# Attention with exponentials added in sets of three tiles, a ring of four tiles, and the context normalised in place

## The edit

The sets of tiles that are added before one product with ones are (0, 1, 2), (3, 4, 5) and (6, 7) instead of four sets of two. The products stand at steps 5, 8 and 10 (8 and 10 are steps 0 and 2 of the next pair). The ring has four tiles instead of three. `cnorm` and `rsum` are no longer buffers of their own but the two halves of `o_sb`, so that the waits of the copies change with them. The norm stands in step 7 ahead of that step's add, and the reciprocal in step 5 instead of 4.

```diff
@@ -420,18 +420,19 @@
     CC = S // HALF
     STACK = 3 * HN
     SLOTS3 = 3
-    RING = 3
+    RING = 4
     BANKS = 3
     TILES = 2 * QT * CC
     MOVES = 12
     GROUPS = 2 * CC
-    SETS = [(0, 1), (2, 3), (4, 5), (6, 7)]
-    SUMS_AT = (3, 5, 7, 9)
+    SETS = [(0, 1, 2), (3, 4, 5), (6, 7)]
+    SUMS_AT = (5, 8, 10)
     ADDED = [kt for tiles in SETS for kt in tiles[1:]]
     ADDS = len(ADDED)
-    NORM_AFTER = 6
+    NORM_AT = 7
+    INVERSE_AT = 5
     UNITS = [(hd, qt) for qt in range(QT) for hd in range(2)]
@@ -487,8 +488,7 @@
         mrow = sb("mrow", [4 * QT, P])
         o_sb = sb("o_sb", [P, 2, HALF])
         srec = sb("srec", [P, GROUPS * HALF // P])
-        rsum = sb("rsum", [P, HALF])
-        cnorm = sb("cnorm", [P, HALF])
+        cnorm, rsum = o_sb[:, 0], o_sb[:, 1]
         ps_s = [ctx.enter_context(nc.psum_tensor(f"ps_s{n}", [P, HALF], F32)) for n in range(BANKS)]
         ps_t = [ctx.enter_context(nc.psum_tensor(f"ps_t{n}", [P, HALF], F32)) for n in range(BANKS)]
         ps_o = ctx.enter_context(nc.psum_tensor("ps_o", [P, 2, HALF], F32))
@@ -570,7 +570,7 @@
                 for g in range(GROUPS):
                     cc, hd = g // 2, g % 2
                     eng.dma_start(ctx_t[HN * u:HN * (u + 1), hd, cc * HALF:(cc + 1) * HALF],
-                                  cnorm[HN * g:HN * (g + 1), :]).then_inc(s_cst, 16)
+                                  cnorm[HN * g:HN * (g + 1)]).then_inc(s_cst, 16)
             load_w(1)
             moves(0)
@@ -607,7 +607,7 @@
                     eng.wait_ge(s_iv, 16 * u)
                     ge(eng, s_cn, u - 1)
                     for g in range(GROUPS):
-                        eng.dma_start(rsum[HN * g:HN * (g + 1), :], inv_d[g:g + 1, :].to_broadcast([HN, HALF]))\
+                        eng.dma_start(rsum[HN * g:HN * (g + 1)], inv_d[g:g + 1, :].to_broadcast([HN, HALF]))\
                             .then_inc(s_rb, 16)
                 if u + 1 < PAIRS:
                     move_mrow(u + 1)
@@ -645,8 +645,7 @@
             def norm(u):
                 eng.wait_ge(s_rb, 16 * GROUPS * (u + 1))
                 eng.wait_ge(s_oc, u + 1)
-                ge(eng, s_cst, 16 * GROUPS * u)
-                eng.tensor_tensor(cnorm[:], o_sb[:, 0], rsum[:], ALU.mult).then_inc(s_cn, 1)
+                eng.tensor_tensor(cnorm, cnorm, rsum, ALU.mult).then_inc(s_cn, 1)
             split_w(1)
             eng.wait_ge(s_ph, 2)
@@ -659,10 +658,10 @@
                 for kt in range(QT):
                     if kt == 1 and u + 4 < PAIRS:
                         split_w(u + 4)
+                    if kt == NORM_AT and u >= 1:
+                        norm(u - 1)
                     if kt in ADDED and not (u == PAIRS - 1 and kt in SETS[-1]):
                         add(u, kt)
-                    if kt == NORM_AFTER and u >= 1:
-                        norm(u - 1)
         @block.tensor
         def _(eng):
@@ -792,12 +791,12 @@
             def copy_context(u):
                 eng.wait_ge(s_pv, QT * (u + 1))
-                ge(eng, s_cn, u)
+                ge(eng, s_cst, 16 * GROUPS * u)
                 eng.activation(o_sb[:, 0], ps_o[:, 0], ACT.Copy).then_inc(s_oc, 1)
             def copy_sums(u):
                 eng.wait_ge(s_on, len(SETS) * (u + 1))
-                ge(eng, s_sd, 16 * u)
+                ge(eng, s_cn, u)
                 eng.activation(o_sb[:, 1], ps_o[:, 1], ACT.Copy).then_inc(s_os, 1)
             for u in range(3):
@@ -884,7 +883,7 @@
                         maximum(w, m)
                         if m == TILES - 1:
                             pack_maxima(w)
-                    if kt == 4 and u >= 1:
+                    if kt == INVERSE_AT and u >= 1:
                         inverse(u - 1)
                     if kt in PROJ_AT and u + 3 < PAIRS:
                         low_part(u + 3, PROJ_AT.index(kt))
@@ -899,9 +898,9 @@
             eng.wait_ge(s_on, len(SETS) * PAIRS)
             eng.wait_ge(s_cn, PAIRS - 1)
             eng.wait_ge(s_cst, 16 * GROUPS * (PAIRS - 1))
-            eng.reciprocal(rsum[:], ps_o[:, 1]).then_inc(s_rs, 1)
+            eng.reciprocal(rsum, ps_o[:, 1]).then_inc(s_rs, 1)
             eng.wait_ge(s_rs, PAIRS)
-            eng.tensor_tensor(cnorm[:], ps_o[:, 0], rsum[:], ALU.mult).then_inc(s_cn, 1)
+            eng.tensor_tensor(cnorm, ps_o[:, 0], rsum, ALU.mult).then_inc(s_cn, 1)
 def send_rows(eng, xe_d, first, q, r):
```

## The computation

```python
attn = jnp.einsum('gqd,gkd->gqk', q, k) * norm
attn = jax.nn.softmax(attn, axis=-1)
ctx = jnp.einsum('gqk,gkd->gqd', attn, v)
```

## Where the time went without the edit

| | |
|---|---|
| median of 3 runs | 1377.16 us (lowest 1375.76) |
| profiled execution, its own time | 1374.49 us |
| its span in the trace | 1372.8 us |
| PE / DVE / ACT / POOL busy, whole span | 92% / 55% / 38% / 39% |
| from 300 to 400 us: PE / DVE / ACT / POOL busy | 99.80 / 65.12 / 56.02 / 63.25 us |
| adds on POOL (L643) | 126 of 2386 ns mean |
| idle of POOL before them | 189.4 us, 186.3 of it for the product with ones (L737) |

### One profiled run, no edit

One profiled execution on the slowest core, in us unless ns is written; L12 is line 12 of the kernel. 1 busy time (PEld: TensorE's weight loads), 2 busy tenths in 40 slices (PEclk: granted clock), 3 DMA queues, 4 the chain that ended last, 5 costly groups with the idle time before them and its releaser, 6 DMA issues. The chain is left out here.

```text
span 1372.8 us, 17954 instructions
## 1 busy us (share of the span) xinstructions
PE 1264.3 (92%) x6136; PEld 777.5 (57%) x6136; DVE 751.8 (55%) x1365; ACT 526.1 (38%) x913; POOL 536.2 (39%) x343
## 2 busy tenths in 40 slices
PE   4989999999999999999587858999999999999996
PEld 2765555555555555543255645666666666666774
DVE  6528666666666666673269872322423242323898
ACT  2521555555555555566312212222222322222432
POOL 2131566666666666567317662000000000003774
PEclk8996999999999999999787757999999999999998
DMA  6522322323222322230356406767677647664851
GB/s 251 216 62 63 71 69 69 71 69 71 70 70 69 71 69 63 62 90 18 94 158 237 120 16 236 293 254 293 238 281 284 255 199 281 267 249 168 283 171 61
DMA packets 79810, 207.09 MB, mean 151 GB/s; under 512 B 22860, under 2 KB 31692, under 8 KB 74867
## 3 DMA queue, kind: packets, MB, share of 16 engines
q1 hardware_dynamic: 69106, 196.59, 43.2%
q0 software_dynamic: 10624, 9.50, 2.3%
HBM read 164.56 MB, written 41.16 MB: 150 GB/s over the span
## 5 line engine op out<-in xcount | busy, mean ns | idle before, releaser
L643 POOL TENSOR_TENSOR acc<-probs 128x1024 f32<-128x1024 f32 x126 | 298.2, 2386 | 189.4 <-PE ps_o L737 186.3
L842 DVE TENSOR_REDUCE mx<-ps_s 128x1 f32<-128x512 f32 x512 | 317.2, 683 | 89.2 <-PE ps_s L689 87.7
L817 ACT ACTIVATE probs<-ps_t 128x512 f32<-128x512 f32 x512 | 271.3, 599 | 143.6 <-PE ps_t L707 126.7
L689 PE MATMUL ps_s<-stack 96*128 96x512 f32 x512 | 220.6, 453 | 4.9 <-issue 3.6
L707 PE MATMUL ps_t<-stack 98*128 98x512 f32 x512 | 206.8, 415 | 3.1 <-ACT probs L817 3.1
L1609 POOL MEMSET e_gu<- 128x4096 f32 x1 | 3.5, 3527 | 408.3 <-PE ps_m L1662 408.3
L689 PEld LDWEIGHTS ps_s<-stack 96*128 96x128 f32 x512 | 98.1, 196 | 102.1 <-DVE mx L842 62.4
L718 PE MATMUL ps_o<-probs,v_all 128*32 128x512 f32 x1024 | 136.4, 605 | 0.0
L1760 DVE TENSOR_TENSOR ws_l<-ws_raw,ws_h 128x1536 fp32r<-128x1536 f32 x44 | 77.2, 1757 | 107.9 <-ACT ws_h L1705 107.9
L707 PEld LDWEIGHTS ps_t<-stack 98*128 98x128 f32 x512 | 96.3, 190 | 69.8 <-ACT probs L817 41.3
L1643 PE MATMUL ps_acc<-ws_h,wp_h 128*128 128x512 f32 x352 | 121.7, 407 | 3.8 <-DVE wp_h L1825 3.8
(11 more groups left out here) (194 smaller groups left out, 1867.1 us busy)
## 6 DMA issues: line engine op xcount, KB each, us to landing
e_gu<-in_wgu SPq DMA_DIRECT2D x16, 2816.0 KB, 10.0
ws_raw<-in_wsh SPq DMA_DIRECT2D x44, 768.0 KB, 7.6
stack<-part SPq DMA_DIRECT2D x184, 128.0 KB, 2.4
e_da<-in_wd_a SPq DMA_DIRECT2D x16, 1024.0 KB, 5.6
e_db<-in_wd_b SPq DMA_DIRECT2D x16, 384.0 KB, 6.2
x_sb<-in_x SPq DMA_DIRECT2D x16, 256.0 KB, 4.2
wm<-in_wmod SPq DMA_DIRECT2D x4, 1024.0 KB, 6.6
xe_d<-zero SPq DMA_DIRECT2D x16, 256.0 KB, 8.5
```

The costliest lines, as they stand in the source:

```text
L643: eng.tensor_tensor(acc[:, hd, :], old, new, ALU.add).then_inc(s_add[hd], 1)
L689: eng.matmul(bank(what), stack[0:STACK, u % SLOTS3, hd, qt * P:(qt + 1) * P], stack[0:STACK, u % SLOTS3, 2 + hd, cc * HALF:(cc + 1) * HALF ...
L817: eng.activation(probs[:, (QT * u + kt) % RING, hd, cc * HALF:(cc + 1) * HALF], ps_t[tile % BANKS][:], ACT.Exp, scale=SCALE).then_inc(s_ex, 1)
L842: eng.tensor_reduce(mx[:, u % 2, at, cc:cc + 1], bank(("S", u, m)), AX.X, ALU.max)\
```

## Measured

The edit cost 1.1% of the run time.

The changed kernel took 1391.0 us (median of 6 runs, 1385.1 to 1391.9) against 1376.05 us before in the same measurement. The ratio is 1.0109, with a 95% interval of 1.0087 to 1.0132: slower by about 15 us. That lies inside the forecast range (1365 to 1392 us), at its upper end, and is nearly four times the +4 us of the forecast sum.

A forecast was written before the change was run, and what follows sets the result against it. The prediction took TensorE to set the attention's pace. It put pairs with projections at -1 to 0 us over twelve and two last pairs at about 3 us each, gave the sum as about +4 us: 1381 us, range 1365 to 1392.

The forecast's parts named there:

- The dropped product saves about 14 us: TensorE in attention: three products with ones instead of four, each about 0.9 us, would save about 14 us over 16 pairs.
- The copy waits for the store: ScalarE's context copy waits some 2.6 us for the previous context's store, the norm standing behind two tiles of adds.
- Pairs with projections come out even, -1 to 0 us over twelve: Pairs with projections: TensorE loses 0.8 us to the copy's wait, what the dropped product saves; -1 to 0 us over twelve.
- GpSimd gets 4.7 us more work per pair ... That fits in the pair: GpSimd in each pair: ten adds instead of eight, 4.7 us more work, which fits in the pair.
- About 3 us for each of two pairs: Last pairs, without projections: copy possible 14.2 us after the adds start, against 9.6, costing about 3 us for each of two.
- The fourth ring slot takes away waits of ScalarE: Ring of four tiles in attention: takes away ScalarE waits of a few tenths of a us each.
- The opposite case, TensorE riding over the whole wait, 1363 us: Strongest way to be not slower: TensorE rides over the copy's whole wait and keeps the 14 us, 1363 us.

## Review

### Why the prediction was right in its direction and too small in its size

(Pairs count from 0 to 15; pairs 13 to 15 have no projections, and steps 8 and 10 are steps 0 and 2 of the next pair.) The measured +15 us has two causes of about equal weight, which take back more than the dropped products with ones save. One is the wait of the context's copy for the store of the context before. The other is GpSimd's longer work in the last three pairs of heads, which have no projections and so leave it less time. With both undone (the norm between the adds of tiles 4 and 5, and tile 5 multiplied by TensorE in the last three pairs) the kernel took 1368.8 us: about 20 us less than the change and 5 less than the kernel before. The forecast priced the first cause and put the second at nothing.

**The dropped product saves about 14 us: right as far as it can be seen.** Each pair with projections takes 33.6 us without the copy's wait, against 34.5 before: 0.9 us a pair, as said. By the add behind step 5 of pair 12 the trace is 11.3 us ahead (561.80 against 573.07), 1.2 of them from before pair 0's add. In the last three pairs no run shows the saving by itself.

**The copy waits for the store, in the way that was told: right.** The forecast gave 2.6 us a pair with projections and named the cause, the norm's place behind two tiles of adds; the trace has 2.88 us. Moving the norm between the two tiles took the wait away and 12 us of the time (1391.0 to 1379.0). With tile 5 multiplied by TensorE in the last three pairs in both kernels, the same move took 9.0 us (1377.8 to 1368.8). The in-place buffers with the norm behind one tile cost nothing (1372.5 against 1374.6 us).

**"Pairs with projections come out even, -1 to 0 us over twelve": nearly right.** It was -2.3 us over the twelve (-3.3 from the start). In most pairs TensorE lost 0.5 us to the wait (34.1 against 33.6), where the forecast had 0.8. In one, near 410 us, the store's issue took 2.78 us instead of 1.74 and the copy waited 3.90 us:

```profile
407.23 2.78 SPq L572 DMA_DIRECT2D ctx_t<-o_sb  x4
...
411.39 0.60 ACT L795 ACTIVATE o_sb<-ps_o 128x512 f32<-128x512 f32 x1 [3.90 <-DMA ctx_t<-o_sb]
```

TensorE then stood 1.40 us, its granted clock was 0.54 from 414.5 to 417 us, and that pair took 36.7 us. Why the issue takes longer there no run shows; with the norm early issues of up to 3.17 us (at 266.36) left the pairs at 33.6 us.

**"GpSimd gets 4.7 us more work per pair ... That fits in the pair": this step failed.** It was held against a pair of 34.5 us. The last distances are 28.7 and 25.0 us before, and in the very last GpSimd already went round without rest: an add of both heads' tiles, 4.7 us, then 1.5 us until TensorE's product had freed the sum, three times over. Ten adds, the norm and three such hand-overs are about 29 us (23.7 + 1.3 + 3 x 1.4, an estimate from the rows), more than those pairs had. TensorE now waits for the adds before the product of step 8, and the two tiles of adds behind step 5 of the last pair stand bare before the end: 21.6 us from there on, against 16.7. With tile 5 of the last pair multiplied directly, that stretch fell to 18.05 us in the trace. With tile 5 direct in the last three pairs and the norm early in both kernels, the time fell from 1379.0 to 1368.8 us. That is the price of the adds alone; with the norm late it fell from 1391.0 to 1377.8, where the move also ends the copy's wait in the last pairs.

**"About 3 us for each of two pairs": right for the wait that it priced, and far too small for those pairs.** From pair 12 on the change cost +19.6 us (+0.4, +6.0, +8.3 and +4.9 for the end). Behind the copy TensorE stood 2.01 and 3.38 us, as told. What was missing is 0.74 and 1.18 us before the product of step 8, the slower clock (next paragraph), about 3 us in each of the two, and the 4.9 us of the end. The terms as told also add up to +5 or +6 us (-1 to 0 and twice 3), not to the +4 given.

**The clock was left out of the sum.** Behind those waits TensorE ran at half clock: from 618.7 to 625.2 us the granted clock is 0.52, the level of 1.2 GHz of the two, and a score takes 0.63 instead of 0.40 us; from 651.0 to 658.8 it is 0.58. At full clock these stretches would have been 3.1 and 3.3 us shorter at most (an estimate: their length times what the clock lacks of 1.00). The Trainium skill, "TensorE: Matmul & The Clock Gate", Part 1, has two levels for a core that works alone, 1.2 and 2.4 GHz, the lower one for an engine that has been idle. The trace agrees on the levels, 0.52 behind the wait and 1.00 before and after. With the norm early and the adds as in the change, the copy's wait was gone, but TensorE waited 2.17 us for the adds and again ran 6.4 us at a clock of 0.50. With tile 5 direct as well its longest stop there was 1.59 us and the clock from 600 to 660 us is 1.00. No run changed the clock alone, so its share is an estimate.

**"The fourth ring slot takes away waits of ScalarE": wrong, and small.** ScalarE waited 14.8 us for GpSimd's adds before and 16.6 us after. In each pair the exponentials of step 7 still wait 0.6 us for the add of tile 4, which frees the slot of tile 3.

**The opposite case, TensorE riding over the whole wait, 1363 us: it did not happen.** In pairs with projections TensorE rode over all but 0.5 of 2.88 us. The run without the wait and without GpSimd's extra adds in the last pairs, 1368.8 us, comes nearest to it. That the total fell inside the range owes something to luck: the range was wide enough for a cost that the forecast did not name.

### What to carry to other kernels

When work is moved onto an engine with slack, hold its chain (its own time plus every hand-over) against the shortest round of the loop, not the usual one: first and last rounds often lack the work that hid it, and what stands in the last round has nothing over it. When a buffer is reused in place, look at what the new wait hangs on and move that early in its engine's queue; here one line's place was worth 9 to 12 us and the in-place reuse itself nothing. A wait of another engine costs little while TensorE has work at hand (0.5 us for one of 2.88 here). Where it leaves TensorE standing, allow for the slower clock behind it too: here stretches of 6.4 to 7.8 us near half clock followed stops of 2.0 to 3.4 us.

### What the runs showed that was not expected

- Soon behind stops of TensorE of 1.40, 2.01 and 3.38 us in the changed kernel the granted clock was near half; the 0.40 us stops of the other pairs left it at 1.00. The length of the stop does not settle it: one of 1.59 us, in the kernel with the norm early and tile 5 direct, left it at 1.00. The low stretch behind the stop of 2.01 us lasted longer (6.5 us) than the stop.
- With the norm moved alone, TensorE's wait for the adds took over part of the copy's place: 2.17 us before the product of step 8, where the changed kernel has 0.74, since the norm's 1.3 us now stand between the two tiles, and the clock fell there too.
- The late norm costs the pairs with projections 9.0 us by the medians, of which the traces show 0.5 us a pair (6 us in twelve) and one long pair, near 410 us. It is in all three traces with the late norm: 36.7 us in the changed kernel, 38.4 with tile 5 direct in the last three pairs (397.26 to 435.68) and 38.7 with tile 5 direct in the last pair alone (397.17 to 435.89). Neither trace with the early norm has it (33.6 us there).
